# One base piece and half of the last multiplied as unsplit fp32, with narrower low products at the end

### Which function is being tuned?

```
x = x + fake_quant(layernorm(x)) @ fake_quant(ctx_4096)
x = x + attention(layernorm(x))              # 32 heads, qkv weights 2048 x 6144, output weights 2048 x 2048
n = layernorm(x)
combine = top-2 of softmax(n @ W_router.T), renormalised       # 8 experts
x = x + n @ W_base.T + b_base + sum_e combine_e * (n @ A_e.T) @ B_e.T * 2
```

### What was edited?

Piece 3 of the first base chunk (`UNSPLIT`) is split by neither engine: four matmuls multiply the raw fp32 piece by fp32 copies of 64 tokens (`x32`), which ScalarE copies once from PSUM. The same is done with the second half of the very last piece (`LAST`), two matmuls; its first half is still split. The low passes of the last two pieces use the 64 high columns alone. TensorE's order at the end becomes: low-rank product, raw half of the last piece, its high first half, low pass of the piece before, low first half. ScalarE copies the low rows of the last chunk after the high first half instead of after the last pass.

```diff
+UNSPLIT = AT["b", 0, PIECES - 1]
+LAST = AT["b", OUT_CH - 1, PIECES - 1]
...
+            def keep_fp32():
+                act.wait_ge(xT_ready, 4 + CH)
+                act.activation(x32, ps[:, OWN_TURN[CH - 1], 0:4 * NQ].rearrange("p (k t) -> p k t", k=4), ACT.Copy)\
+                   .then_inc(x32_ready, 1)
...
-                    act.wait_ge(w_used, len(ORDER))
+                    act.wait_ge(low_summed, 1)
                 for part in out_parts(c):
                     act.activation(low_rows[:, c, part], ps[NQ:P, BANK["b", c], part], ACT.Copy).then_inc(low_ready, 1)
...
-                split(i)
+                if i not in (UNSPLIT, LAST):
+                    split(i)                      # on ScalarE and on VectorE
...
                 if i == first_b:
                     split_extra(AW_PIECES)
+                    keep_fp32()
...
             def store_out(c):
+                if c == OUT_CH - 1:
+                    dve.wait_ge(w_used, len(ORDER))
...
+                if i == LAST:
+                    return ((range(KP // 2), *first),)
...
+            def narrow_low(i, closes=False):
+                s, c, j = ORDER[i]
+                for steps, _, arrived in halves(i):
+                    pe.wait_ge(*arrived)
+                    for k in steps:
+                        ins = pe.matmul(ps[0:NQ, BANK[s, c], :], own3[:, j * KP + k, 0, :],
+                                        w[:, i % SLOTS, 1, columns(k)], start=False,
+                                        stop=closes and k == halves(i)[-1][0][-1], skip_group_check=True)
+                return ins
+            def from_raw(i, steps):
+                s, c, j = ORDER[i]
+                slot, count = weight_ring(i)
+                pe.wait_ge(x32_ready, 1)
+                pe.wait_ge(raw_in[slot], count)
+                for k in steps:
+                    ins = pe.matmul(ps[0:NQ, BANK[s, c], :], x32[:, k, :], raw[:, slot, columns(k)],
+                                    start=False, stop=False)
+                return ins
...
-                    if i < len(ORDER) - 1:
+                    if i + 1 not in (UNSPLIT, LAST, len(ORDER)):
                         own_pass(i + 1, own_x3, 0)
...
-                    own_pass(i, own_x3, 1, closes=i == len(ORDER) - 1).then_inc(w_used, 1)
+                    if i == UNSPLIT:
+                        from_raw(i, range(KP)).then_inc(w_used, 1)
+                    elif i == LAST:
+                        narrow_low(i, closes=True).then_inc(w_used, 1)
+                    elif i + 1 == LAST:
+                        from_raw(LAST, range(KP // 2, KP))
+                        own_pass(LAST, own_x3, 0, closes=True).then_inc(low_summed, 1)
+                        narrow_low(i).then_inc(w_used, 1)
+                    else:
+                        own_pass(i, own_x3, 1).then_inc(w_used, 1)
```

More of the change, by code:

```diff
@@ L162, in perceiver_layer @@
         h_parts = work[:, 6, 0:2 * AW]
+        x32 = work[:, 5, 0:KP * NQ].rearrange("p (k t) -> p k t", k=KP)
         ps = ctx.enter_context(nc.psum_tensor("ps", [P, 8, COLS], fp32))
@@ L191, in perceiver_layer @@
         xn_turned, xT_hi_ready, xT_ready = sem("xn_turned"), sem("xT_hi_ready"), sem("xT_ready")
+        x32_ready = sem("x32_ready")
         extra_hi_ready, extra_ready, lora_done = sem("extra_hi_ready"), sem("extra_ready"), sem("lora_done")
@@ L208, in perceiver_layer @@
         hw_turned, hwT_ready = sem("hw_turned"), sem("hwT_ready")
-        out_summed, out_ready = sem("out_summed"), sem("out_ready")
+        out_summed, out_ready, low_summed = sem("out_summed"), sem("out_ready"), sem("low_summed")
         stored = sem("stored")
@@ L230, in weight_ring, with splits @@
             return ring(CTX_PIECES + i)
+        def splits(i):
+            return i + 1 - (i > UNSPLIT)
         def extra_parts(n):
@@ L627, in split @@
                 part = HALVES[1] if i in HURRY else slice(0, PIECE)
-                dve.wait_ge(w_hi_ready, i + 1)
+                dve.wait_ge(w_hi_ready, splits(i))
                 dve.tensor_tensor(w[:, i % SLOTS, 1, part], raw[:, slot, part], w[:, i % SLOTS, 0, part].bitcast(fp32),
@@ L766, in _ @@
                        .then_inc(hwT_ready, 1)
-                split(i)
+                if i not in (UNSPLIT, LAST):
+                    split(i)
                 for s, g in after.get(i, ()):
@@ L869, in halves @@
             def halves(i):
-                whole = (w_hi_ready, i + 1), (w_ready, i + 1)
+                whole = (w_hi_ready, splits(i)), (w_ready, splits(i))
                 if i not in HURRY:
@@ L955, in own_pass @@
                 s, c, j = ORDER[i]
+                final = halves(i)[-1][0][-1]
                 for steps, *arrived in halves(i):
@@ L959, in own_pass @@
                         ins = pe.matmul(ps[:, BANK[s, c], :], lhs(j * KP + k), w[:, i % SLOTS, part, columns(k)],
-                                        start=opens and k == 0, stop=closes and k == KP - 1)
+                                        start=opens and k == 0, stop=closes and k == final)
+                return ins
[16 more added lines that the diff above has]
+                                    start=False, stop=False)
                 return ins
```

### What does the profiler show before the change?

How to read it: one execution, slowest core, us unless ns; L and a number is a source line. 1 busy time by engine, 2 the same in 40 slices (tenths; PEclk the granted TensorE clock), 3 DMA queues, 4 the chain that set the end, 5 groups by cost and what they waited for, 6 DMA issues and landing times.

```text
span 297.0 us, 2983 instructions; the slowest of 8 cores (295.9 to 297.5 us)
## 1 busy us (share of the span) xinstructions
PE 248.2 (84%) x1093; PEld 172.8 (58%) x1093; DVE 221.1 (74%) x207; ACT 204.1 (69%) x209; POOL 12.0 (4%) x31
## 2 busy tenths in 40 slices
PE   0006997699979999899997999979998879898994
PEld 0003443247758888678884787857855545556773
DVE  1334471469878987979678787886967999879995
ACT  2365844216788995968877759776686685869971
POOL 8300000021000000000000000000000000000000
PEclk9999999989999999999999999999999999999999
DMA  7999999999999999999999999999999999999941
GB/s 187 294 333 337 351 331 345 332 346 342 336 341 341 327 349 330 339 337 344 327 346 343 335 348 334 348 341 314 334 348 345 343 312 328 329 352 339 349 163 35
DMA packets 13718, 95.45 MB, mean 321 GB/s; under 512 B 1720, under 2 KB 1864, under 8 KB 2312
## 3 DMA queue, kind: packets, MB, share of 16 engines
q1 hardware_dynamic: 13488, 95.23, 95.2%
q10 hardware_dynamic: 152, 0.02, 0.0%
q0 software_dynamic: 64, 0.01, 0.0%
HBM read 95.00 MB, written 0.26 MB: 321 GB/s over the span
## 4 chain that ended last, share of the span: by engine, by line
DMA 38%; PE 31%; DVE 18%; ACT 10%; issue 2%; SPq 0%; DVEq 0%; ACTq 0%
DMA raw<-ctx_pieces 13%; DMA raw<-ow_pieces 13%; DVE w L629 13%; DMA raw<-qkv_pieces 12%; PE ps L927 11%; PE ps L932 6%; ACT w L353 5%; PE ps L959 5%; ACT ctx_space L335 2%; PE ps L854 2%; PE ps L840 2%; PE ps L846 1%; DVE aw L636 1%; PE ps L895 1%; ACT xn L485 1%
## 5 line engine op out<-in xcount | busy, mean ns | idle before, releaser
L629 DVE TENSOR_TENSOR w<-raw,w 128x2048 fp32r<-128x2048 f32 (+1 forms) x72 | 159.5, 2229 | 29.1 <-ACT w L353 28.7
L353 ACT ACTIVATE w<-raw 128x2048 fp32r<-128x2048 f32 (+1 forms) x72 | 133.7, 1867 | 28.5 <-DMA raw<-qkv_pieces 17.0
L927 PE MATMUL ps<-w,xT 128*128 128x512 f32 x256 | 66.3, 400 | 0.0
L959 PE MATMUL ps<-w,xT 128*128 128x512 f32 x192 | 51.9, 406 | 8.3 <-DVE w L629 6.6
L927 PEld LDWEIGHTS ps<-w,xT 128*128 128x128 f32 x256 | 48.6, 195 | 9.6 <-issue 0.9
L959 PEld LDWEIGHTS ps<-w,xT 128*128 128x128 f32 x192 | 33.8, 188 | 21.6 <-DVE w L629 12.6
L959 PE MATMUL ps<-w,att 128*128 128x512 f32 x120 | 33.0, 410 | 6.7 <-DVE w L629 6.3
L932 PE MATMUL ps<-w,xT 128*128 128x512 f32 x128 | 35.9, 402 | 0.4
L335 ACT ACTIVATE ctx_space<-raw,quant,inv_s 128x2048 uint8<-128x2048 f32 x8 | 16.8, 2098 | 25.7 <-DMA raw<-ctx_pieces 22.6
L959 PEld LDWEIGHTS ps<-w,att 128*128 128x128 f32 x120 | 21.0, 188 | 19.5 <-DVE w L629 12.5
L932 PEld LDWEIGHTS ps<-w,xT 128*128 128x128 f32 x128 | 24.1, 195 | 8.0 <-DVE w L629 3.7
(11 more groups left out here) (141 smaller groups left out, 194.7 us busy)
## 6 DMA issues: line engine op xcount, KB each, us to landing
raw<-qkv_pieces SPq DMA_DIRECT2D x48, 1024.0 KB, 17.0
raw<-ctx_pieces SPq DMA_DIRECT2D x16, 1024.0 KB, 17.3
raw<-ow_pieces SPq DMA_DIRECT2D x16, 1024.0 KB, 12.1
raw<-base_pieces SPq DMA_DIRECT2D x8, 1024.0 KB, 12.4
ctx_space<-aw_pieces SPq DMA_DIRECT2D x2, 544.0 KB, 8.0
x<-x_in SPq DMA_DIRECT2D x1, 1024.0 KB, 7.2
ctx_space<-expert_b_in SPq DMA_DIRECT2D x1, 512.0 KB, 9.3
out<-x SPq DMA_DIRECT2D x1, 128.0 KB, 2.3
```

The source lines that it names most:

```text
L353: act.activation(w[:, i % SLOTS, 0, part], raw[:, slot, part], ACT.Copy).then_inc(w_hi_ready, 1)
L629: dve.tensor_tensor(w[:, i % SLOTS, 1, part], raw[:, slot, part], w[:, i % SLOTS, 0, part].bitcast(fp32), ALU.subtract).then_inc(w_ready, 1)
L927: pe.matmul(rows, lhs(j * KP + k, part), w[:, slot, 0, columns(k)], start=j == 0 and k == 0 and part == 0, stop=False)
L959: ins = pe.matmul(ps[:, BANK[s, c], :], lhs(j * KP + k), w[:, i % SLOTS, part, columns(k)], start=opens and k == 0, stop=closes and k == K ...
```

### How long did it take before?

| What | Before |
|---|---|
| Median time of 3 runs | 298.96 us |
| Span of the profiled execution, slowest core | 297.5 us (cores: 295.9 to 297.5) |
| TensorE matmul busy | 246.8 us (83%) |
| VectorE busy | 221.7 us (75%) |
| ScalarE busy | 203.7 us (68%) |
| Mean HBM rate over the span | 320 GB/s |
| 282 to 288 us: TensorE, VectorE, ScalarE busy of 6.00 | 5.95, 5.82, 4.20 |
| 288 to 294 us: TensorE, VectorE, ScalarE busy of 6.00 | 5.67, 5.47, 2.84 |
| Granted TensorE clock from 270 us on | 1.00 |

### Faster or slower?

New time over old: 1.0075, so slower.

The changed kernel takes 301.50 us (median of 6 runs, 300.38 to 308.85) against 299.15 us for the kernel before (6 runs, 298.76 to 299.44). The ratio is 1.0075, 95% interval 1.0058 to 1.0092: slower by 2.2 us (1.7 to 2.8). The profiled execution took 300.38 us, the fastest of the six; its span is 298.6 us on the slowest core.

A forecast was written before the change was run, and what follows sets the result against it. The prediction took a nearly continuous TensorE to end the chain from 286 us on, after VectorE's splits set the pace. It summed 298.96 + 2.75 - 0.4 = 301.3 us, range 300.0 to 302.4.

The forecast's parts named there:

- TensorE runs almost without slack beside VectorE's splits: Base stage: VectorE's 2.24 us splits set the pace to about 286 us; then TensorE is nearly continuous and ends the chain.
- An fp32 matmul costs 0.87 us, six cost 5.2: TensorE, base stage: each raw 512-column fp32 matmul is two instructions 0.43 us apart; six add 5.2 us, net 2.2 us.
- Twelve split matmuls go, at 0.25 us, 3.0 us: TensorE, base stage: the change removes twelve split matmuls of 0.25 us each, 3.0 us of work.
- the 0.2 to 0.3 us earlier that was predicted: Fifth base piece: its high pass still waits for ScalarE, until about 282.2 us, against 282.46 before.
- Waits of TensorE for splits, about 0.7 us, go: TensorE after the fifth piece's high pass: the earlier waits for splits, about 0.7 us, disappear.
- TensorE ends 2.5 to 3.0 us later: End of TensorE's chain: it finishes at 296.2 to 296.7 us instead of 293.66.
- VectorE's low parts are ready about 2 us earlier, and that comes to nothing: Base stage: a shorter VectorE queue readies low parts about 2 us earlier, worth nothing behind a full TensorE.
- Narrow low products save no time: Low passes on TensorE: the narrow products stream the same 512 columns, so they save no time.
- The early copy takes 0.4 us off the tail: Tail: copying the low rows earlier removes ScalarE's 0.42 us, from 293.70 to 294.12 us.
- The sum: Whole kernel: 298.96 us plus 2.75 for TensorE's later end minus 0.4 for the tail, 301.3 us.
- The rival in the prediction: TensorE: fp32 matmuls with 64 stationary columns cost say 0.45 us, work falls 0.3, kernel ends at 298.0; chance of faster 0.06.

### Why was the prediction right, and where its steps were off?

The prediction said 301.3 us (300.0 to 302.4), slower with a chance of 0.90; the measured time is 301.50 us, ratio 1.0075 (1.0058 to 1.0092). The main cause of the loss is TensorE's own time in six unsplit fp32 matmuls, on an engine without slack: they hold it for 5.44 us, where the twelve split matmuls that they replace need 2.76 us. When each of the six was replaced by two fp32r matmuls and nothing else was changed, the stretch from the first base split to TensorE's last matmul (median of the eight cores) fell from 27.11 to 24.02 us, where the kernel before has 23.78, and the kernel took 299.13 us, level with the kernel before (ratio 0.9983, 0.9959 to 1.0007).

- **TensorE runs almost without slack beside VectorE's splits.** Right. After the change it was busy for 14.81 of the last 14.81 us, and the chain of waits has nothing else in it.
- **An fp32 matmul costs 0.87 us, six cost 5.2.** This is the term that was mis-sized, slightly. They measured 0.895 us in the group of four and 0.93 in the group of two, 5.44 us in all, and each of the four changes between fp32 and fp32r added about 0.09 us, 0.37 together, which the prediction did not count. The Trainium skill, "FP8 and Floating Point Precision", section "TensorE Precision Notes", says that true fp32 takes four passes through the array. The trace agrees: 0.895 us against 0.23 us for one fp32r matmul of the same 512 columns is a factor of 3.9.
- **Twelve split matmuls go, at 0.25 us, 3.0 us.** They are 0.23 us apart, 2.76 us. The prediction rightly did not count on the four high products of the fourth piece: before the change they ran ahead of the high pass of the fifth, which still had to wait for ScalarE. That pass began 12.30 us after the first base split, before the change 12.53 (slowest core of each), the 0.2 to 0.3 us earlier that was predicted.
- **Waits of TensorE for splits, about 0.7 us, go.** They go, but they were 0.55 us: before the change twelve matmuls near the end took 3.01 us instead of 2.74, the last eight 2.16 instead of 2.00, and the step behind the transposition 0.32 instead of 0.20.
- **TensorE ends 2.5 to 3.0 us later.** It ended 3.33 us later, 27.11 against 23.78 us after the first base split. The raw products (0.24 us more than predicted) and the uncounted changes (0.37) are about the whole of what is above the middle of that range.
- **VectorE's low parts are ready about 2 us earlier, and that comes to nothing.** The first half is wrong. Counted from the first base split (slowest core of each kernel), the low part of the fifth piece was ready 1.5 us earlier and that of the sixth 1.2 us, but the last two half pieces that are still split 0.65 us later than before, as ScalarE waited 2.50 us for a transposition that TensorE now does behind the raw products. The second half is right: TensorE waited for none of them. With all splits done again but the raw products kept, the stretch to TensorE's last matmul grew by only 0.21 us, all of it ahead of the fifth piece's high pass, which waits for ScalarE. The whole time of that kernel was 0.9 us longer than the changed kernel's (302.41 us, ratio 1.0101, 1.0077 to 1.0124), and where the rest comes from stays open.
- **Narrow low products save no time.** Right: eight took 2.00 us with 64 stationary columns and 2.00 us with 128.
- **The early copy takes 0.4 us off the tail.** Right: what comes after the last matmul fell from 3.84 to 3.44 us. With every piece split as before and only the narrow low products, the order at the end and the early copy kept, the kernel took 298.59 us, ratio 0.9970 (0.9950 to 0.9989), the one part of the change that gains.
- **The sum.** The base stage and the tail together grew by 2.93 us, not 2.35. That the time grew by only 2.2 us, and so met the forecast almost to the number, is luck: the missing 0.7 us fits a base stage that starts earlier, for which the prediction has no term. The profiled execution of the changed kernel began its base stage at 267.2 us on the median core, against 268.75 before; but it was 1.1 us faster than the kernel's median. Five variants with the same instructions ahead of that stage began it at 267.9 to 268.4 us, 0.35 to 0.85 us earlier than the kernel before. Why is not known.
- **The rival in the prediction: at 0.45 us an fp32 matmul the kernel would gain 1 us and take 298.0.** The run with two fp32r matmuls for each raw product (0.46 us for each pair) is this case, and it took 299.13 us where the kernel before took 299.30. Its ratio does not exclude a gain of 1 us (0.9959 to 1.0007), but its base stage and tail together are only 0.16 us shorter than before. Even at half the price the freed time on the splitting engines would have brought nothing but the shorter tail.

By parts: the fourth piece alone as raw fp32 gave 301.39 us (ratio 1.0067, 1.0037 to 1.0097; last stage and tail +2.26 us). Half of the last piece alone, with the shorter tail, gave 300.05 us where the kernel before took 299.30 (ratio 1.0011, 0.9987 to 1.0035; +0.56 us): the 0.94 us that two raw products cost over four split ones takes back the tail's 0.4 and more, and there, with the fourth piece split, ScalarE's copy of the tokens in fp32 costs another 0.27 us.

### What carries over to other kernels?

Unsplit fp32 matmuls move work from the engines that split onto TensorE: 0.9 us here for what a high and a low fp32r matmul do in 0.46. In this kernel that bought nothing, as TensorE did not wait; look at what ends last after the piece in question, not at which engine is busiest before it. Judge a bundled change by its parts: here the copy of the low rows ahead of the last low passes gained 0.4 us and hid behind a loss of 3 us. Measure the changed stage from a fixed point in it: its length was the same within 0.05 us on seven of eight cores after the change, while whole times moved by a microsecond with the start of the stage.

### What did the runs show of the hardware?

- A change between fp32r and fp32 matmuls costs TensorE a little by itself. The intervals between starts around the raw products were 1.12, 0.57, 1.02 and 0.57 us, and 1.04, 0.46, 0.94 and 0.47 us with fp32r matmuls in the same places: 0.08 to 0.11 us for each change, 0.37 us for four. TensorE in the changed kernel, slowest core:

```profile
280.34 1.20 PE L984 MATMUL ps<-w,xT 128*128 128x512 f32 x4 [0.25 <-ACT w L370]
281.46 3.65 PE L1006 MATMUL ps<-raw,work 128*64 128x512 f32 x8
285.04 0.73 PE L876 MATMUL ps<-att 128*128 128x512 f32 x2
285.61 1.09 PE L984 MATMUL ps<-w,xT 128*128 128x512 f32 x4
...
290.16 1.09 PE L1035 MATMUL ps<-expert_bs,hwT 128*128 128x512 f32 x4
291.18 1.93 PE L1006 MATMUL ps<-raw,work 128*64 128x512 f32 x4
293.04 0.73 PE L984 MATMUL ps<-w,xT 128*128 128x512 f32 x2
293.61 1.54 PE L994 MATMUL ps<-w,xT 128*64 128x512 f32 x6
```

- The recorded duration of a matmul instruction tells little of its price: a half of an fp32 matmul is recorded with 592 ns and an fp32r matmul with 392 ns, but they hold the engine for about 450 ns (3.58 us for eight) and 230 ns (1.84 us for eight). The price is in the distance between starts.
- Halving the stationary columns from 128 to 64 shortens the recorded weight load (133 to 137 ns against 188) but not the pace of matmuls with 512 columns: eight in 2.00 us either way.
